# A decoder layer's software pipeline: opening and closing turns written out per engine, and fp32 stages set side by side

## The chip, the cores and the metric

The kernel runs on one core of a Trainium2 chip. A core has five engines that each work through an instruction stream of their own, in order: TensorE (matmuls and transposes), VectorE, ScalarE, GpSimd, and SyncE, which here only issues DMAs. They wait for each other through semaphores. The metric is device time in microseconds (us) from launch to end. In the profile's rows PE is TensorE, DVE is VectorE, ACT is ScalarE and POOL is GpSimd; L656 is line 656 of the kernel before.

## The reference

It is one decoder layer over 32 batches of 256 rows by 256 columns, each with a context of 120 rows. All is fp32.

```
x = LN(x + decay_attention(x))      # 64 channels, scores times a decay mask, no softmax
x = LN(x + xattn(x, context))       # the block below
x = LN(x + ffn(x))                  # 16 blocks of 64 hidden columns; a router keeps the top 4 per row

xattn: h   = LN(causal_self_attention(x) + x) * gamma + beta
       h   = LN(cross_attention(h, context) + h) * gamma + beta
       out = relu(LN(relu(h @ W1 + b1) + h) * gamma + beta)
ffn:   mask = top4(softmax(x @ router_w.T + router_b))
       y    = (relu(x @ w1.T + b1) masked) @ w2.T + b2
```

## The kernel before

**Precision.** Most products run in the format fp32r, as a sum of three: each operand is split into a rounded part (`_hi`) and what the rounding left (`_lo`), and hi times hi, lo times hi and hi times lo are added up in one PSUM bank. ScalarE makes most `_hi` copies out of PSUM, VectorE (for inputs GpSimd) the `_lo` rests. A few stages run in plain fp32 instead: all transposes by TensorE (`x1t`, `zt`, `z3t`, `x2t` of four matmuls, `lt` and `mt` of one), the cross-attention's scores `cs`, and the first eight matmuls of `ctx`.

**Steps.** The work on one batch is cut into named steps, and each engine has a function for each of its own steps. On TensorE, in the order in which one batch goes through them:

- decay attention: `qkv`, `sc`, `ret`, `out1` (bank pA); then the residual's norm `ln1`
- `ctx`, the context's keys and values (bank pV)
- self-attention: `x1t`, `g`, `s` (scores), `v`, `pt` (transposes of the probabilities), `pv`; then `ln2`
- cross-attention: `zt`, `cs`, `cpt`, `cpv` (bank pC); then `ln3`
- the dense layer: `z3t`, `w1` (bank pD); then `ln4`, `x2sum` and `ln5`
- the router: `x2t`, `lg` (logits), `lt` (their transpose), `mt` (the mask's transpose) (bank pE)
- the block FFN: `h0` to `h3` (hidden, banks pH0 and pH1), `y0` and `y1` (the two halves of the output, both in bank pH0); then `ln6` and the store.

A step of the same name on another engine is what that engine does to this stage's data: ScalarE's `zt` copies `hT`, the transposed input of the cross-attention, out of PSUM, which `cs` waits for; ScalarE's `lg` copies the logits' sum into `logit_T`, which `lt` waits for; VectorE's `z3t` makes `z3T_lo`, which `w1` waits for; VectorE's `cpt` makes `prcT_lo`, which `cpv` waits for; VectorE's `h0` to `h3` make `hid_lo`, and its `y1` forms `ysum`, the FFN's output with its residual. `h0` of a batch waits for `ysum` of the batch before, as both use bank pH0; `h1` waits for the `hid_lo` of `h3` of the batch before, `h2` and `h3` for those of `h0` and `h1`. Each norm `ln1` to `ln6` is a chain over three engines: statistics on VectorE (for `ln2` in its step `pv`, for `ln3` in `cpv`, for `ln4` in `w1`, for `ln5` in `x2sum`), four small operations on GpSimd (`norm_scale`, line 447; `small` in the rows), then two activations on ScalarE (`normed`, line 1019). For `ln2`, `ln3` and `ln4` GpSimd also multiplies by gamma and adds beta (`affine`, line 458). GpSimd's `xs` and `cx` make the low parts of the inputs.

**The pipeline.** What is not written in the steps is their order. Each engine has one list in `TURN` of pairs (step, lag): in turn i it does, in the list's order, each step for batch i - lag, if there is such a batch. So a turn holds one step of each kind, each for another batch, and all engines go through their lists in order, whatever is ready. With 32 batches and a largest lag of 6 there are 38 turns.

```
def turn(i, par):
    for name, lag in order:
        b = i - lag
        if not isinstance(b, int) or 0 <= b < NB:
            steps[name](b, (par + lag) % 2)
```

`run` (line 271) writes out turns 0 to 7 one by one, then loops over turns 8 to 31, two per pass, and writes out turns 32 to 37, always by the same cyclic list. In the first turns most steps have no batch yet, and in the last most have none left, so the list shrinks to a few steps with long dependences between them; no other order is made for these ends. SyncE has its own fixed order of loads and stores (line 364). In the first batches some steps of TensorE begin with dummy matmuls (`spin`, line 556), and the weights are prepared inside the steps of batch 0.

## Time and profile before

| | |
|---|---|
| runs | 973.42, 973.45, 974.73 us (median 973.45) |
| the profiled execution | 973.48 us, of which the span from first to last instruction is 971.7 us |
| TensorE busy | 933.7 us of the span, 7692 matmuls |
| VectorE, GpSimd, ScalarE busy | 769.3, 662.6, 647.9 us |
| mean granted clock of TensorE | 0.993 of full speed |

The runs are whole times of the device. The rows below come from the profiled execution, with times counted from the start of its span; its own time is 1.8 us more than the span. A busy time is the sum of an engine's instructions; a matmul's end is modelled, so TensorE's busy time can hold short stalls.

### The profile page before, as it was taken

What the parts mean: (1) busy time and instruction counts of PE and PEld (TensorE: products, weight loads), DVE (VectorE), ACT (ScalarE), POOL (GpSimd) and SP (SyncE); (2) the same over time, 40 slices, a digit from 0 to 9 for tenths busy, and PEclk for the clock granted to TensorE, in tenths of its full rate; (3) what the DMA queues carried; (4) which work ended last, traced back from release to release, by engine and by line L of the source; (5) the groups of instructions that cost most, each with busy time, mean ns of one, the idle gap of its engine ahead of it and who ended that gap; (6) DMA issues with size and microseconds to landing.
All of it is one profiled execution on the core that took longest, in us unless ns stands there. A gap on an engine that the chain in (4) does not pass through costs nothing.

```text
span 971.7 us, 23261 instructions
## 1 busy us (share of the span) xinstructions
PE 933.7 (96%) x7692; PEld 915.5 (94%) x7692; DVE 769.3 (79%) x2166; ACT 647.9 (67%) x1648; POOL 662.6 (68%) x1132
## 2 busy tenths in 40 slices
PE   6887999999999999999999999999999999999886
PEld 4776999999999999999999999999999999999786
DVE  3778888888888888888888888888888888887652
ACT  3656777667676766767776667677766767775542
POOL 6378676776677677667677766777677677766651
PEclk9999999999999999999999999999999999999999
DMA  7400000111110011111100111110011111000000
GB/s 178 142 28 28 28 23 18 38 39 40 37 37 26 11 37 37 37 37 37 37 11 27 37 37 37 37 37 22 16 37 37 37 37 37 11 10 3 11 23 23
DMA packets 41253, 34.73 MB, mean 36 GB/s; under 512 B 12632, under 2 KB 40960, under 8 KB 41216
## 3 DMA queue, kind: packets, MB, share of 16 engines
q1 hardware_dynamic: 41216, 34.26, 11.7%
q8 instruction: 20, 0.33, 0.1%
q14 instruction: 17, 0.14, 0.1%
HBM read 25.84 MB, written 8.39 MB: 35 GB/s over the span
## 4 chain that ended last, share of the span: by engine, by line
PE 88%; POOL 4%; DVE 3%; ACT 2%; DMA 1%; issue 1%; SPq 1%; ACTq 0%; POOLq 0%; DVEq 0%
PE pH L827 18%; PE pH L809 18%; PE pV L544 9%; PE pB L544 8%; PE pA L544 7%; PE pC L544 5%; PE pD L544 4%; PE pH L812 3%; PE pB L697 2%; PE pE L544 2%; PE pC L656 1%; PE pE L656 1%; PE pD L656 1%; PE pB L656 1%; PE pB L704 1%
## 5 line engine op out<-in xcount | busy, mean ns | idle before, releaser
L459 POOL TENSOR_TENSOR work<-work,g_row 128x512 f32<-128x512 f32 x96 | 123.7, 1289 | 126.3 <-ACT work L1023 126.3
L1023 ACT ACTIVATE work<-work,small 128x256 f32<-128x256 f32 x320 | 171.1, 595 | 36.5 <-POOL small L456 36.5
L452 POOL TENSOR_TENSOR small<-small,half 128x2 f32<-128x2 f32 x192 | 139.8, 728 | 15.0
L1134 DVE BATCH_NORM_STATS2 st<-work 128x6 f32<-128x256 f32 x384 | 144.6, 419 | 6.6
L809 PE MATMUL pH<-x2T_hi,w_hi 128*128 128x256 f32 x512 | 145.9, 285 | 2.5 <-DVE work L1305 1.5
L827 PE MATMUL pH<-w_hi,hid_hi 128*128 128x256 f32 x512 | 146.5, 286 | 0.0
L827 PE MATMUL pH<-w_hi,hid_lo 128*128 128x256 f32 x512 | 144.9, 283 | 0.0
L809 PE MATMUL pH<-x2T_lo,w_hi 128*128 128x256 f32 x512 | 144.6, 282 | 0.0
L827 PE MATMUL pH<-w_lo,hid_hi 128*128 128x256 f32 x512 | 144.0, 281 | 0.0
L809 PE MATMUL pH<-x2T_hi,w_lo 128*128 128x256 f32 x512 | 143.9, 281 | 0.0
L809 PEld LDWEIGHTS pH<-x2T_hi,w_hi 128*128 128x128 f32 x512 | 96.7, 189 | 3.3 <-issue 3.3
L827 PEld LDWEIGHTS pH<-w_hi,hid_hi 128*128 128x128 f32 x512 | 96.6, 189 | 0.0
L827 PEld LDWEIGHTS pH<-w_lo,hid_hi 128*128 128x128 f32 x512 | 96.6, 189 | 0.0
L809 PEld LDWEIGHTS pH<-x2T_lo,w_hi 128*128 128x128 f32 x512 | 96.5, 188 | 0.0
L809 PEld LDWEIGHTS pH<-x2T_hi,w_lo 128*128 128x128 f32 x512 | 96.3, 188 | 0.0
L461 POOL TENSOR_TENSOR work<-work,be_row 128x512 f32<-128x512 f32 x64 | 92.7, 1449 | 5.0
L827 PEld LDWEIGHTS pH<-w_hi,hid_lo 128*128 128x128 f32 x512 | 96.0, 187 | 0.0
L1296 DVE SCALAR_TENSOR_TENSOR hid_lo<-pH,hid_hi 128x512 fp32r<-128x512 f32 x128 | 86.2, 686 | 7.7 <-ACT hid_hi L1015 6.9
L1015 ACT ACTIVATE hid_hi<-pH 128x512 fp32r<-128x512 f32 x128 | 75.4, 589 | 9.3 <-PE pH L812 8.5
L1023 ACT ACTIVATE x<-work,small 128x256 f32<-128x256 f32 x64 | 35.0, 595 | 66.8 <-POOL small L456 66.8
L812 PE MATMUL pH<-maskT,expand 128*128 128x256 f32 x256 | 74.7, 292 | 0.0
L450 POOL TENSOR_TENSOR small<-mv,eps_xattn 128x2 f32<-128x2 f32 x96 | 18.9, 196 | 76.3 <-DVE mv L1138 76.3
(238 smaller groups left out, 3093.4 us busy)
## 6 DMA issues: line engine op xcount, KB each, us to landing
xT_sb<-in_xT SPq DMA_DIRECT2D x32, 256.0 KB, 3.0
x_sb<-in_x SPq DMA_DIRECT2D x32, 256.0 KB, 2.7
out<-work SPq DMA_DIRECT2D x32, 256.0 KB, 2.3
ctx_sb<-in_ctxT SPq DMA_DIRECT2D x32, 120.0 KB, 2.1
work<-in_w1T SPq DMA_DIRECT2D x1, 1024.0 KB, 8.7
work<-in_w2T SPq DMA_DIRECT2D x1, 1024.0 KB, 11.2
work<-in_basisT SPq DMA_DIRECT2D x1, 256.0 KB, 3.8
work<-in_WqT SPq DMA_DIRECT2D x1, 256.0 KB, 3.8
```

Source lines behind the costliest of these rows:

```text
L452: pool.tensor_tensor(rstd[k][:, :], ve[k][:, :], half[:, :], ALU.pow).then_inc(s_norm[k], 1)
L459: pool.tensor_tensor(zg[:, :, :], z[:, :, :], each(g_row), ALU.mult).then_inc(s_g, 1)
L461: pool.tensor_tensor(out_t[:, :, :], zg[:, :, :], each(be_row), ALU.add).then_inc(s_b, 1)
L544: mm = pe.matmul(out_ap, lhs, rhs, start=(n == 0), stop=(n == len(terms) - 1))
L656: mm = pe.transpose(bank_ap[:, S * k + P * c:S * k + P * c + P], src[:, c, cols(k)], ident[:, :])
L809: pe.matmul(pH[f % 2][:, cols(n, S)], lhs, rhs, start=(m == 0), stop=False)
L812: mm = pe.matmul(pH[f % 2][:, cols(n, S)], expand[:, c, :], maskT[par][:, :], start=False, stop=True)
L827: mm = pe.matmul(pH[0][:, cols(c, E)], lhs, rhs, start=(n == 0), stop=(n == len(terms) - 1))
L1015: act.activation(hid_hi[:, 2 * f:2 * f + 2, :].rearrange("p a b -> p (a b)"), pH[f % 2][:, :], ACT.Relu).then_inc(s_hhi[f], 1)
L1023: a = act.activation(dst[:, c, :], src[:, c, :], ACT.Identity, scale=rstd[k][:, c:c + 1], bias=shift[k][:, c:c + 1])
L1134: t = dve.bn_stats(st[k][:, c, :], src[:, c, :])
L1296: dve.scalar_tensor_tensor(hid_lo[:, pair, :].rearrange("p a b -> p (a b)"), pH[f % 2][:, :], 0.0, hid_hi[:, pair, :].rearrange("p a b -> ...
```

## The change

No step's work is altered. Three things change in the order in which the engines do the steps:

- **Steady turns.** The lists in `TURN` are new. On TensorE `ctx` now follows `z3t` directly (before, `lg` lay between), `lt` follows `x1t`, `y1` is done before `x1t` and `y0` after `lt`, and some neighbours are swapped (`out1` and `h3`, `h1` and `v`, `x2t` and `pt`). ScalarE's and VectorE's lists begin at another place of the cycle and have some neighbours swapped; GpSimd's list is cut at another place, so its lags grow by one for most steps, and the largest lag is 7.
- **Opening.** What the first six turns did is taken from a list `OPENING` of pairs (step, batch) for each engine. The order in it is written for these turns alone.
- **Closing.** What turns 30 on did is taken from lists `CLOSING`, in the same way.

Between them turns 6 to 9 are written out and turns 10 to 29 looped, by `TURN`. SyncE keeps its order; only its loop begins at turn 10.

The diff, cut: of the long lists the parts nearest to the two ends of the kernel.

```diff
 
 TURN = {
     "tensor": [
-        ("out1", 1), ("h3", 5), ("pv", 2), ("z3t", 3), ("lg", 4), ("ctx", 1), ("lt", 4), ("w1", 3), ("y0", 5),
-        ("x1t", 1), ("y1", 5), ("zt", 2), ("qkv", 0), ("mt", 4), ("cs", 2), ("g", 1), ("h0", 4), ("sc", 0),
-        ("cpt", 2), ("s", 1), ("h1", 4), ("cpv", 2), ("v", 1), ("ret", 0), ("h2", 4), ("x2t", 3), ("pt", 1),
+        ("h3", 5), ("out1", 1), ("pv", 2), ("z3t", 3), ("ctx", 1), ("lg", 4), ("w1", 3), ("y1", 5), ("x1t", 1),
+        ("lt", 4), ("y0", 5), ("zt", 2), ("qkv", 0), ("mt", 4), ("cs", 2), ("g", 1), ("h0", 4), ("sc", 0),
+        ("cpt", 2), ("s", 1), ("v", 1), ("cpv", 2), ("h1", 4), ("ret", 0), ("h2", 4), ("pt", 1), ("x2t", 3),
     ],
     "scalar": [
-        ("ln1", 2), ("lg", 5), ("ctx", 2), ("ln2", 3), ("x1t", 2), ("zt", 3), ("ln4", 4), ("qkv", 1), ("cx", 1),
-        ("mt", 5), ("g", 2), ("cs", 3), ("cpt", 3), ("sc", 1), ("h0", 5), ("vs", 1), ("s", 2), ("h1", 5),
-        ("ln5", 4), ("xs", 0), ("ret", 1), ("v", 2), ("x2t", 4), ("pt", 2), ("ln6", 6), ("ln3", 3), ("h2", 5),
-        ("z3t", 3), ("lt", 4), ("h3", 5),
+        ("zt", 3), ("ln4", 4), ("qkv", 1), ("cx", 1), ("mt", 5), ("g", 2), ("cs", 3), ("cpt", 3), ("sc", 1),
+        ("vs", 1), ("h0", 5), ("s", 2), ("v", 2), ("h1", 5), ("ln5", 4), ("ret", 1), ("pt", 2), ("h2", 5),
+        ("x2t", 4), ("ln3", 3), ("z3t", 3), ("h3", 5), ("xs", 0), ("ln6", 6), ("lt", 4), ("ln1", 1), ("ln2", 2),
+        ("x1t", 1), ("ctx", 1), ("lg", 4),
     ],
     "vector": [
-        ("y1", 5), ("cs", 2), ("qkv", 0), ("g", 1), ("x2sum", 3), ("sc", 0), ("cpt", 2), ("s", 1), ("h0", 4),
-        ("sl", 0), ("cpv", 2), ("ret", 0), ("h1", 4), ("v", 1), ("pt", 1), ("x2t", 3), ("out1", 0), ("z3t", 2),
-        ("h2", 4), ("h3", 4), ("pv", 1), ("lg", 3), ("w1", 2), ("ctx", 0), ("tk", 3), ("x1t", 0),
+        ("z3t", 3), ("pv", 2), ("h3", 5), ("w1", 3), ("lg", 4), ("x1t", 1), ("tk", 4), ("y1", 5), ("ctx", 1),
+        ("cs", 2), ("qkv", 0), ("g", 1), ("x2sum", 3), ("sc", 0), ("cpt", 2), ("s", 1), ("sl", 0), ("h0", 4),
+        ("cpv", 2), ("h1", 4), ("v", 1), ("ret", 0), ("pt", 1), ("h2", 4), ("x2t", 3), ("out1", 0),
     ],
     "gpsimd": [
-        ("ln2", 3), ("x2sum", 4), ("cx", 1), ("y1", 6), ("cpv", 3), ("ln5", 4), ("ln3", 3), ("out1", 1),
-        ("pv", 2), ("xs", 0), ("w1", 3), ("ln4", 3),
+        ("cx", 2), ("y1", 7), ("cpv", 4), ("ln5", 5), ("ln3", 4), ("out1", 2), ("pv", 3), ("xs", 1), ("w1", 4),
+        ("ln4", 4), ("ln2", 3), ("x2sum", 4),
     ],
 }
+
+OPENING = {
+    "tensor": [
+        ("qkv", 0), ("sc", 0), ("ret", 0), ("out1", 0), ("ctx", 0), ("x1t", 0), ("qkv", 1), ("g", 0), ("sc", 1),
+        ("s", 0), ("v", 0), ("ret", 1), ("pt", 0), ("out1", 1), ("pv", 0), ("ctx", 1), ("x1t", 1), ("zt", 0),
+        ("qkv", 2), ("cs", 0), ("g", 1), ("cpt", 0), ("sc", 2), ("s", 1), ("cpv", 0), ("v", 1), ("pt", 1),
+        ("ret", 2), ("out1", 2), ("z3t", 0), ("pv", 1), ("ctx", 2), ("w1", 0), ("x1t", 2), ("zt", 1),
+        ("qkv", 3), ("g", 2), ("cs", 1), ("s", 2), ("sc", 3), ("cpt", 1), ("cpv", 1), ("v", 2), ("ret", 3),
+        ("x2t", 0), ("pt", 2), ("out1", 3), ("z3t", 1), ("pv", 2), ("ctx", 3), ("w1", 1), ("lg", 0), ("x1t", 3),
+        ("lt", 0), ("zt", 2), ("qkv", 4), ("cs", 2), ("mt", 0), ("g", 3), ("h0", 0), ("sc", 4), ("s", 3),
...
+    ],
+    "scalar": [
+        ("xs", 0), ("qkv", 0), ("cx", 0), ("sc", 0), ("vs", 0), ("ret", 0), ("xs", 1), ("ln1", 0), ("x1t", 0),
+        ("cx", 1), ("ctx", 0), ("qkv", 1), ("g", 0), ("vs", 1), ("sc", 1), ("s", 0), ("v", 0), ("ret", 1),
+        ("pt", 0), ("ln1", 1), ("xs", 2), ("cx", 2), ("x1t", 1), ("ln2", 0), ("ctx", 1), ("zt", 0), ("qkv", 2),
+        ("cs", 0), ("g", 1), ("xs", 3), ("cpt", 0), ("sc", 2), ("vs", 2), ("s", 1), ("v", 1), ("ret", 2),
+        ("pt", 1), ("ln3", 0), ("z3t", 0), ("cx", 3), ("ln1", 2), ("ln2", 1), ("x1t", 2), ("zt", 1), ("ln4", 0),
+        ("ctx", 2), ("g", 2), ("qkv", 3), ("cs", 1), ("cpt", 1), ("sc", 3), ("vs", 3), ("s", 2), ("ln5", 0),
+        ("ret", 3), ("v", 2), ("x2t", 0), ("pt", 2), ("ln3", 1), ("z3t", 1), ("ctx", 3), ("xs", 4), ("ln1", 3),
+        ("lt", 0), ("ln2", 2), ("x1t", 3), ("lg", 0), ("zt", 2), ("ln4", 1), ("qkv", 4), ("mt", 0), ("cx", 4),
+        ("g", 3), ("h0", 0), ("cs", 2), ("cpt", 2), ("sc", 4), ("vs", 4), ("s", 3), ("h1", 0), ("ret", 4),
...
+    ],
+    "vector": [
+        ("qkv", 0), ("sc", 0), ("sl", 0), ("ret", 0), ("out1", 0), ("x1t", 0), ("qkv", 1), ("g", 0), ("sc", 1),
+        ("ctx", 0), ("s", 0), ("sl", 1), ("v", 0), ("ret", 1), ("pt", 0), ("out1", 1), ("pv", 0), ("x1t", 1),
+        ("cs", 0), ("ctx", 1), ("qkv", 2), ("g", 1), ("sc", 2), ("cpt", 0), ("sl", 2), ("s", 1), ("cpv", 0),
+        ("v", 1), ("pt", 1), ("ret", 2), ("out1", 2), ("z3t", 0), ("pv", 1), ("w1", 0), ("x1t", 2), ("ctx", 2),
+        ("g", 2), ("cs", 1), ("qkv", 3), ("x2sum", 0), ("sc", 3), ("cpt", 1), ("s", 2), ("sl", 3), ("cpv", 1),
...
+    ],
+    "gpsimd": [
+        ("xs", 0), ("cx", 0), ("out1", 0), ("xs", 1), ("cx", 1), ("out1", 1), ("pv", 0), ("xs", 2), ("ln2", 0),
+        ("cx", 2), ("xs", 3), ("cpv", 0), ("ln3", 0), ("out1", 2), ("pv", 1), ("w1", 0), ("ln4", 0), ("ln2", 1),
+        ("x2sum", 0), ("cx", 3), ("cpv", 1), ("ln5", 0), ("ln3", 1), ("out1", 3), ("pv", 2), ("xs", 4),
+        ("w1", 1), ("ln4", 1), ("ln2", 2), ("x2sum", 1),
+    ],
+}
+
+CLOSING = {
+    "tensor": [
...
+        ("pv", 30), ("z3t", 29), ("ctx", 31), ("lg", 28), ("w1", 29), ("y1", 27), ("lt", 28), ("x1t", 31),
+        ("y0", 27), ("zt", 30), ("mt", 28), ("g", 31), ("cs", 30), ("h0", 28), ("s", 31), ("cpt", 30),
+        ("v", 31), ("cpv", 30), ("pt", 31), ("h1", 28), ("h2", 28), ("x2t", 29), ("h3", 28), ("z3t", 30),
+        ("pv", 31), ("lg", 29), ("w1", 30), ("y1", 28), ("lt", 29), ("zt", 31), ("y0", 28), ("cs", 31),
+        ("mt", 29), ("h0", 29), ("cpt", 31), ("h1", 29), ("cpv", 31), ("h2", 29), ("x2t", 30), ("h3", 29),
+        ("z3t", 31), ("lg", 30), ("w1", 31), ("lt", 30), ("y1", 29), ("y0", 29), ("mt", 30), ("h0", 30),
+        ("h1", 30), ("h2", 30), ("x2t", 31), ("h3", 30), ("lg", 31), ("y1", 30), ("lt", 31), ("y0", 30),
+        ("mt", 31), ("h0", 31), ("h1", 31), ("h2", 31), ("h3", 31), ("y0", 31), ("y1", 31),
+    ],
+    "scalar": [
...
+        ("lg", 28), ("ln4", 29), ("zt", 30), ("g", 31), ("mt", 28), ("cs", 30), ("cpt", 30), ("h0", 28),
+        ("s", 31), ("pt", 31), ("ln5", 29), ("v", 31), ("h1", 28), ("h2", 28), ("x2t", 29), ("ln3", 30),
+        ("z3t", 30), ("ln6", 27), ("lt", 29), ("h3", 28), ("ln2", 31), ("lg", 29), ("zt", 31), ("ln4", 30),
+        ("mt", 29), ("cs", 31), ("cpt", 31), ("h0", 29), ("ln5", 30), ("h1", 29), ("h2", 29), ("ln3", 31),
+        ("x2t", 30), ("z3t", 31), ("h3", 29), ("lt", 30), ("ln6", 28), ("lg", 30), ("ln4", 31), ("mt", 30),
+        ("h0", 30), ("h1", 30), ("ln5", 31), ("h2", 30), ("x2t", 31), ("h3", 30), ("lt", 31), ("lg", 31),
+        ("ln6", 29), ("mt", 31), ("h0", 31), ("h1", 31), ("h2", 31), ("ln6", 30), ("h3", 31), ("ln6", 31),
+    ],
+    "vector": [
...
+        ("s", 31), ("cpt", 30), ("h0", 28), ("cpv", 30), ("v", 31), ("pt", 31), ("h1", 28), ("x2t", 29),
+        ("h2", 28), ("z3t", 30), ("pv", 31), ("h3", 28), ("w1", 30), ("lg", 29), ("tk", 29), ("y1", 28),
+        ("cs", 31), ("x2sum", 30), ("cpt", 31), ("h0", 29), ("cpv", 31), ("h1", 29), ("h2", 29), ("x2t", 30),
+        ("z3t", 31), ("h3", 29), ("w1", 31), ("lg", 30), ("tk", 30), ("y1", 29), ("x2sum", 31), ("h0", 30),
+        ("h1", 30), ("h2", 30), ("x2t", 31), ("h3", 30), ("lg", 31), ("tk", 31), ("y1", 30), ("h0", 31),
+        ("h1", 31), ("h2", 31), ("h3", 31), ("y1", 31),
+    ],
+    "gpsimd": [
...
+        ("y1", 27), ("ln3", 30), ("ln5", 29), ("pv", 31), ("w1", 30), ("ln4", 30), ("ln2", 31), ("x2sum", 30),
+        ("cpv", 31), ("y1", 28), ("ln3", 31), ("ln5", 30), ("w1", 31), ("ln4", 31), ("y1", 29), ("x2sum", 31),
+        ("y1", 30), ("ln5", 31), ("y1", 31),
+    ],
+}
+
+OPENING_TURNS, CLOSING_TURNS = 6, 2
...
         def run(eng, order, steps):
 
             def turn(i, par):
-                for name, lag in order:
+                for name, lag in TURN[order]:
                     b = i - lag
                     if not isinstance(b, int) or 0 <= b < NB:
                         steps[name](b, (par + lag) % 2)
 
+            for name, b in OPENING[order]:
+                steps[name](b, b % 2)
             first = LAG + 2 + LAG % 2
-            for i in range(first):
+            for i in range(OPENING_TURNS, first):
                 turn(i, i % 2)
-            with eng.Fori(first, NB - 1, 2) as i:
+            with eng.Fori(first, NB - CLOSING_TURNS - 1, 2) as i:
                 turn(i, 0)
                 turn(i + 1, 1)
-            for i in range(NB, NB + LAG):
-                turn(i, i % 2)
+            for name, b in CLOSING[order]:
+                steps[name](b, b % 2)
 
...
-            run(pool, TURN["gpsimd"], dict(
+            run(pool, "gpsimd", dict(
                 xs=xs, cx=cx, out1=out1, pv=pv, ln2=ln2, cpv=cpv, ln3=ln3, w1=w1, ln4=ln4, x2sum=x2sum, ln5=ln5,
                 y1=y))
...
```

## Rows read from the trace of the kernel before

**Rows 1.** The page's busy times: engine, us busy (share of span), instructions.

```profile
PE 933.7 (96%) x7692; PEld 915.5 (94%) x7692; DVE 769.3 (79%) x2166; ACT 647.9 (67%) x1648; POOL 662.6 (68%) x1132
```

**Rows 2.** Stretches: from:to, us, busy us (xN) PE PEld DVE ACT POOL, PEclk, DMA, GB/s.

```profile
31.00:97.00 66.00, 53.94 (x381) 47.59 (x380) 49.00 (x134) 42.40 (x106) 45.74 (x70) 0.97 0.12 36
...
129.00:885.00 756.00, 756.00 (x6395) 752.67 (x6394) 634.70 (x1803) 531.91 (x1367) 537.57 (x916) 1.00 0.10 31
885.00:964.50 79.50, 69.99 (x563) 67.03 (x561) 44.44 (x123) 37.16 (x88) 39.15 (x67) 1.00 0.04 15
```

**Rows 3.** The chain of waits in a steady turn: start, us, what.

```profile
481.28 1.60 PE pV L544 x14
...
484.40 2.88 PE pH L827 x24
487.27 0.44 PE pB L656 x4
487.71 2.88 PE pH L827 x24
```

**Rows 4.** TensorE's timeline at the same place: start, us, instruction.

```profile
487.11 0.60 PE L656 MATMUL pB<-ident,x 128*128 128x128 f32 x4
487.47 0.37 PE L827 MATMUL pH<-w_hi,hid_hi 128*128 128x256 f32 x1
487.67 0.28 PE L827 MATMUL pH<-w_lo,hid_hi 128*128 128x256 f32 x1
```

**Rows 5.** VectorE's timeline in the same turn; in brackets the idle time before.

```profile
481.47 0.69 DVE L1128 TENSOR_TENSOR z3T_lo<-pD,z3T_hi 128x512 fp32r<-128x512 f32 x1 [0.65 <-ACT z3T_hi L883]
```

**Rows 6.** TensorE's waits, 880 to 966 us: us in total, times, longest.

```profile
PE pE L782 <- ACT logit_T L990: 2.5, 3, 0.8
PE pC L544 <- DVE prcT_lo L1186: 2.2, 1, 2.2
PE pC L544 <- ACT work L965: 2.0, 2, 1.0
PE pH L809 <- DVE work L1305: 1.5, 2, 0.8
PE pH L809 <- DVE hid_lo L1296: 0.9, 2, 0.6
```

**Rows 7.** Timelines of TensorE (one row) and ScalarE, 20 to 23 us.

```profile
20.63 0.27 PE L626 MATMUL pA<-dsc_lo,v_both 128*128 128x128 f32 x1
...
21.97 0.63 ACT L902 ACTIVATE x_hi<-xT_sb 128x512 fp32r<-128x512 f32 x1 [3.49 <-DMA xT_sb<-in_xT]
22.50 0.37 ACT L908 ACTIVATE ret_sums<-pA 128x256 fp32r<-128x256 f32 x1
```

**Rows 8.** GpSimd's timeline in the opening.

```profile
61.84 0.20 POOL L450 TENSOR_TENSOR small<-mv,eps_xattn 128x2 f32<-128x2 f32 x1 [2.75 <-DVE mv L1138]
...
70.75 1.78 POOL L466 TENSOR_TENSOR x_lo<-xT_sb,x_hi 128x512 fp32r<-128x512 f32 x1
```

**Rows 9.** The chain of waits in the closing: start, us, what.

```profile
904.64 5.75 PE pH L827 x48
910.40 0.45 PE pC L656 x4
...
911.89 0.98 ACT work L1023 x2
...
915.63 1.76 DVE work L1263
...
918.82 0.95 PE pC L544 x6
...
926.90 1.48 PE pD L544 x12
...
936.39 0.70 DVE work L1263
...
940.95 0.66 PE pE L656 x4
```

More of the change, by code:

```diff
@@ L829, in output @@
                 return step
-            run(pe, TURN["tensor"], dict(
+            run(pe, "tensor", dict(
                 qkv=qkv, sc=sc, ret=ret_, out1=out1, ctx=ctx_, x1t=x1t, g=g, v=v, s=s_, pt=pt, pv=pv, zt=zt,
@@ L1050, in ln6 @@
                 normed(6, o_sb[par], ysum, b)
-            run(act, TURN["scalar"], dict(
+            run(act, "scalar", dict(
                 xs=xs, vs=vs, sc=sc, ln1=ln1, ln2=ln2, ln3=ln3, ln4=ln4, ln5=ln5, ln6=ln6,
@@ L1306, in y @@
                 stats(6, ysum, s["ysum"], b)
-            run(dve, TURN["vector"], dict(
+            run(dve, "vector", dict(
                 qkv=qkv, sl=sl, ret=ret_, ctx=ctx_, g=g, v=v, pt=pt, cpt=cpt, sc=sc, out1=out1, x1t=x1t, s=s_, pv=pv,
```

45 rows, old and new, of tables (CLOSING, OPENING) are left out of this document.

## Prediction

> **What bounds the kernel now.** I read the page's busy times first, then the span in stretches, then the chain of waits, then TensorE's waits at both ends. TensorE is busy 96% of the span and no other engine over 79% [rows 1]: it is the bound, and what can be won is the time in which it stands. Where it stands is seen by stretch: from 129 to 885 us it is busy in every microsecond, and the 6395 matmuls there are 26.9 turns of 238, so a turn takes 28.1 us [rows 2]. In the opening, 31 to 97 us, it stands 12.1 of 66 us (and part of its busy time there is dummy matmuls, `spin`); in the closing, 885 to 964.5 us, 9.5 of 79.5 [rows 2]. The change is therefore worth what it saves in these two stretches, plus or minus what it does to a steady turn, which stands some 27 times.
>
> **What the change removes, adds and moves.** No instruction is added or removed. Counted over the lists, each engine's opening holds exactly the steps of its own new turns 0 to 5, and each closing those of turns 30 on. SyncE's queue keeps its order; its waits on `x1p`, `xl`, `ctx_mm` and `ln6` find them no later. So only waits change.
>
> *Steady turn: fp32 stages side by side.* Plain fp32 stages are the transposes, `cs` and the first half of `ctx`. The new order pairs `z3t` with `ctx` and `x1t` with `lt`, two switches from fp32 to fp32r fewer per turn. What a switch costs, the trace tells two ways. By starts, the first fp32r matmul behind four transposes is 0.20 us ahead of the next, where its like in a run of 24 take 0.12 [rows 3, 4]: 0.08 a switch. By ends, `y0` takes 2.88 us for 24, `x1t` 0.44 for 4 and `y1` right behind it 2.88 again, as if nothing came before [rows 3]: the 0.08 is only taken out of the last transpose's record. A fixed cost per run of fp32 would also show between a run of 4 and one of 8: `ctx` is 14 matmuls in 1.60 us, less 6 of 0.12 leaves 0.88 for 8, 0.11 each, just what the run of 4 gives [rows 3]. I take zero; the two decimals leave 0.03 a switch, 2 x 0.03 x 27 = 1.6 us, as the bound of this reading.
>
> *Steady turn: new waits.* With each step at its duration from the trace I laid the new cyclic orders over one turn. GpSimd's is the old one, only cut elsewhere. ScalarE and VectorE swap neighbours. The tightest product for TensorE is `z3T_lo`, which `w1` needs: now VectorE is done with it at 482.16 [rows 5] and `ctx` ends at 482.88 [rows 3], so TensorE comes over 0.7 us later. After, `ctx` (1.60) and `lg` (0.48) still lie between `z3t` and `w1`, only `lt` (0.11) has left: the slack stays near 0.7. Next come `hid_lo` of `h1` before `h3` (0.8) and of `h0` before `h2` (0.9). Steady turns: 0, bounds -1.6 and, if that slack of 0.7 is misjudged by half a microsecond in each, +13.
>
> *Closing.* TensorE's recorded waits here are 2.5 for `logit_T`, 2.2 for `prcT_lo`, 2.0 for `hT` (the ACT work of line 965), 1.5 for `ysum` (VectorE line 1305) and 0.9 for `hid_lo` [rows 6].
> 1. Up to the end of `w1(30)`, at 904.64 [rows 9]. `cs(30)` stood 1.0 for `hT` with only `mt` before it; now `g(31)`, 12 matmuls of 0.12, lies between. `lt(29)` stood 0.8; now the 2.9 us of `y1(28)` stand before it. With two restarts of the array, and less 0.3 for a new wait of `h3(28)` behind VectorE's `v(31)` and `pt(31)`: -2.1.
> 2. `cpv(31)`. The old chain ran `y0,y1` 5.75, `zt(31)` at 910.40, `hT`, `ln4(30)` at 911.89, VectorE's `x2sum(30)` at 915.63, `prcT_lo`, `cpv(31)` at 918.82: 14.2 after `w1(30)` [rows 9]. Now `zt(31)` comes between the `y` halves, at +3.2 (held by `ln2(31)`, not +5.76). But ScalarE has `lg(29)` before `zt(31)`, and its logits come from VectorE only behind `w1(30)`, at +4.0: `lg` to 4.5, `hT` to 5.5, `ln4` to 6.6, GpSimd 2.6 to 9.2, `x2sum` and its statistics to 12.1, `prcT_lo` to 12.5. That is -1.7.
>    In this chain `x2sum(30)` took 1.76 us, while `x2sum(31)` with GpSimd idle took 0.70 [rows 9]. GpSimd starts `ln2(31)` right behind `ln4(30)` in both orders, so I keep 1.76. The Trainium skill ("SBUF — State Buffer", the section on its two separate sides) says that VectorE with two SBUF inputs and GpSimd share a port pair that whichever starts first holds for its whole instruction. The trace agrees, the 1.06 more being what was left of GpSimd's pass; had VectorE got there first, the sum would end 1.06 us lower.
> 3. From `cpv(31)` to the end of `w1(31)`, at 928.38: a chain through `csum`, `ln3` and `z3T`, whose links stay. `h3(29)` no longer sets its pace and `lt(30)` moves behind `w1(31)`: -0.6. One step is put behind another that waits: ScalarE's `x2t(30)` behind `ln3(31)`; that delays `lg(30)` to just before `w1(31)` can start, so at no cost.
> 4. `w1(31)` to `x2t(31)`: 12.57 before (928.38 to 940.95 [rows 9]), again a chain (`fsum`, `ln4`, `x2sum`, `ln5`); -0.2.
> 5. `lt(31)` moves from before `y(30)` to between its halves: -1.0 with the restart.
> The 1.5 for `ysum` stays: both halves of `y` fill one bank, and `h0` waits for its release in any order. Sum -5.6. Bounds: 0 if the queues give it all back, and 9.5 - 1.5 = 8.0 if every other wait went.
>
> *Opening.* First, ScalarE's old list had `xs(1)` ahead of `ret(0)`: it waited 3.49 us for `xT` of batch 1, to 21.97, and copied `ret_sums` at 22.50, though TensorE had finished `ret(0)` by 20.90 [rows 7]. The new list has `ret(0)` first, and nothing else feeds `out1(0)`: -1.6, and the weights' rounding, GpSimd's norm and `ln1(0)` all follow it. Second, `v(0)` goes ahead of `ret(1)`, in time in which ScalarE stood: -0.5 at `pv(0)`. Third, `xs(2)`, `cx(2)` and `x1t(1)` now stand before `ln2(0)`, which `zt(0)` waits for: +0.5. Fourth, GpSimd stood 2.75 us to 61.84 and then was the bound; `xs(3)`, 1.78 us of that run at 70.75 [rows 8], moves into the gap. But the next link then waits for VectorE's `w1(0)` statistics, so of 1.78 about 0.4 is kept. Fifth, before `zt(2)` ScalarE now does `x1t(3)` and `lg(0)` ahead of `hT`: +0.3. Sum -1.7. Bounds: 0, and 1.6 + 0.5 + 1.8 = 3.9 with no giving back.
>
> **Sum.** -5.6 - 1.7 + 0 = -7.3 from the profiled execution's 973.48 (971.7 of span and 1.8 around it). The median of the runs, 973.45, is 0.03 away, nothing beside the rest. Predicted: 966.2 us.
>
> **The rivals.**
> - *Switches do cost.* If the 0.08 of [rows 4] is real time, two a turn over 27 turns are 4.3 us more: 961.9. For it: the row itself. Against: the ends [rows 3], and 4 and 8 giving one price. 0.12.
> - *One end only.* A late link eats the closing's or the opening's gain: in the closing the chain of point 2 is the one that is not slack, and `ln2(31)` or `lg(29)` late by 1.7 makes it the old one; the links behind it then keep most of their old waits. -2 to -4: 969.5 to 971.4, centre 970.5. For it: the chains of points 3 and 4 barely move, so the closing is bounded by latency as much as by TensorE. 0.16.
> - *No change.* TensorE's waits only change place: within 1.95 us of 973.45. For it: 12.1 us of opening is largely a chain of one batch through all engines, which no order shortens. 0.08.
> - *Slower: a new wait in each steady turn.* Place: `w1` waiting for `z3T_lo`, because VectorE comes late from `out1`'s statistics, which now stand just ahead of it. Price: 27 times the wait; from 0.27 us a turn it eats the 7.3, and 0.5 gives 979.7. Against: slack of 0.7 by my reckoning. 0.06.
>
> **How the numbers follow.** The forecast has 0.58; its own range is 963.5 to 969.4 (opening 0 to -3, closing -4 to -7). Two tenths of a per cent, 1.95 us, is about what a measurement of this kernel tells from none. Faster is the forecast, the first and the second rival, 0.86; same 0.08; slower 0.06. The range that leaves out 2 in 10 runs from the first rival's 961.9, less half a microsecond, to the second's top: 961.4 to 971.2.
>
> **What would show it.** Right: the fully busy stretch still at 28.1 us a turn; ScalarE's `ret_sums` of batch 0 near 21 us; TensorE saturated some 1.7 us earlier; no `logit_T` wait and at most a small `hT` wait in the closing, `prcT_lo` near 1 us, `ysum` still 1.5; TensorE's idle time down from 38 to near 31 us. Wrong: a turn under 28.0 (switches cost) or over 28.3 with a wait named (`z3T_lo`, `hid_lo`); a closing whose waits have the old sum under new names.

## The result and the profile after

The changed kernel takes 972.44 us (median of 17 runs, 968.25 to 975.07), the kernel before beside it 973.93 (972.66 to 975.34). The ratio is 0.9983, 95% interval 0.9976 to 0.9991: about 1.7 us faster. Forecast were 7.3 us. The profiled execution took 973.6 us, with a span of 971.9 (before 971.7), so this one execution shows none of the gain; the parts below are read from it and from a second trace of the same kernel.

The page's busy times after (against [rows 1]):

```profile
PE 937.9 (97%) x7692; PEld 917.9 (94%) x7692; DVE 779.5 (80%) x2166; ACT 648.9 (67%) x1648; POOL 660.3 (68%) x1132
```

The same stretches as in [rows 2]:

```profile
31.00:97.00 66.00, 52.83 (x355) 47.58 (x354) 46.71 (x119) 38.69 (x96) 42.35 (x64) 0.90 0.11 33
...
129.00:885.00 756.00, 755.30 (x6376) 750.46 (x6375) 642.50 (x1797) 532.00 (x1367) 536.68 (x913) 1.00 0.10 31
885.00:964.50 79.50, 74.93 (x604) 71.85 (x602) 47.70 (x137) 40.20 (x95) 40.30 (x71) 1.00 0.04 14
```

In the closing TensorE now stands (is idle) 4.6 us instead of 9.5. In the opening it stands 13.2 us instead of 12.1 [rows 2], gets through 355 matmuls instead of 381, and its mean clock is 0.90 instead of 0.97. The steady turns are as full as before but for 0.7 us. Over the whole span the idle time falls from 38.0 to 34.0 us, but the same 7692 matmuls are busy 4.2 us longer (in the second trace 35.3 us idle and 0.1 longer busy).

A sharper reading is by step: the start of one and the same TensorE step in the trace of before, less its start in another trace. Positive is sooner. `qkv(0)` is the first step, g(5) the first at which the steady turns are full; "end" is the difference of the spans. The kernels are those of the experiments below.

| kernel | qkv(0) | g(0) | w1(0) | w1(1) | g(5) | g(28) | w1(31) | end |
|---|---|---|---|---|---|---|---|---|
| after | -1.6 | +2.2 | -2.0 | -2.9 | -3.9 | -4.5 | -1.2 | -0.2 |
| after, second trace (5) | -0.4 | +3.5 | +0.2 | -0.5 | -1.5 | -1.7 | +1.6 | +2.6 |
| opening in the old order (1) | -1.6 | -0.2 | +1.4 | -1.5 | -2.2 | -2.5 | +0.9 | +1.9 |
| closing in the old order (2) | -1.8 | +1.9 | -1.4 | -2.0 | -3.0 | -3.5 | -6.4 | -6.4 |
| dummies at 57 us (4) | -0.5 | +3.3 | +2.3 | -0.3 | -1.4 | -2.2 | +1.0 | +2.1 |
| `s(1)` ahead of `sl(2)` (3) | -0.8 | +2.8 | +1.2 | +0.8 | -0.3 | -1.2 | +2.1 | +3.1 |
| `xs(3)` late (6) | -0.2 | +3.7 | +1.3 | +0.4 | -0.5 | -0.7 | +2.6 | +3.6 |
| `x1t(4)` between the `y` halves (7) | -3.1 | -0.2 | -1.5 | -1.9 | -3.1 | -4.0 | -0.7 | +0.3 |
| branch moved (8) | -0.2 | +3.7 | +0.1 | -0.8 | -1.8 | -2.0 | +1.3 | +2.2 |
| last turn in steady order (10) | -3.3 | +0.2 | -2.7 | -3.1 | -4.1 | -4.3 | -1.1 | -0.1 |
| 3 and 6 both (9) | -0.3 | +2.4 | +3.3 | +0.7 | -0.3 | -0.8 | +2.5 | +3.5 |
| both, `xs(1)` first (14) | -3.8 | -1.2 | -1.8 | -3.0 | -4.0 | -4.4 | -1.1 | 0.0 |
| both, `x2sum(2)` late (13) | -0.4 | +3.6 | +2.9 | +1.9 | +0.4 | +0.2 | +3.5 | +4.6 |
| `x2sum(0)` behind `cpt(1)` (11) | -0.7 | +3.3 | +0.1 | -3.5 | -4.4 | -4.7 | -1.4 | -0.3 |

So the start of the kernel is won, the rest of the opening loses more than that, steady turns keep what there is, and the closing gives 4.3 us back. The two traces of the same kernel differ by 2.3 us at g(5); verdicts are therefore taken from the timed ratios and the traces say only where.

Half of that difference is there before any step whose order was changed. `qkv(0)` begins at 11.0 us before and, in the five traces whose steps are alike up to `w1(0)` (the two after and those of runs 7, 8 and 10), at 11.1 to 14.2. In two of the five the eight matmuls that build a weight ahead of it take 1.57 us, and the span is 969.1 and 969.4; in the other three they take 2.93, and it is 971.4 to 971.9. TensorE's timeline, the second trace first, then the first:

```profile
7.76 1.57 PE L664 MATMUL pA<-work 128*128 128x192 f32 x8 [1.70 <-DMA work<-in_ocT]
6.99 2.93 PE L664 MATMUL pA<-work 128*128 128x192 f32 x8 [0.90 <-DMA work<-in_ocT]
```

Why they take longer is not shown (the granted clock reads 1.00 from 7 to 9 us in both). The new order passes a late start on: `out1(0)` follows `qkv(0)` by 9.3 to 10.4 us in all five. The old order takes part of it up, as ScalarE's `xs(1)` there waits for its transfer until 22 us (21.97 before, 22.13 in run 1): the trace of run 1, whose start has the old order, begins 1.6 us later than before and comes to `out1(0)` only 0.2 later.

Where the opening loses is seen at 57 us. TensorE's timeline after; it ends `v(1)` and stands for `pt(1)`:

```profile
57.23 0.28 PE L664 MATMUL pV<-Wv_hi,x1T_both 128*128 128x256 f32 x1
60.16 0.90 PE L824 MATMUL pB<-ident,pr 128*128 128x128 f32 x3 [2.64 <-ACT pr L1062]
```

VectorE's timeline after, in front of that; `nmax` is the maximum that ScalarE's `pr` needs:

```profile
55.09 2.79 DVE L1278 TENSOR_TENSOR dsc_lo<-dsc,dsc_hi 128x384 fp32r<-128x384 f32 x1 [0.26 <-ACT dsc_hi L1003]
57.80 0.28 DVE L1280 TENSOR_TENSOR v_both<-pA,v_both 128x128 fp32r<-128x128 f32 x1
...
58.65 0.41 DVE L1328 TENSOR_REDUCE nmax<-pB 128x1 f32<-128x256 f32 x1
```

GpSimd's timeline after (the weights' low parts of `cx(2)`, then `xs(3)`):

```profile
53.66 2.55 POOL L606 TENSOR_TENSOR w_lo<-work,w_hi 128x512 fp32r<-128x512 f32 x2
56.18 1.28 POOL L586 TENSOR_TENSOR x_lo<-xT_sb,x_hi 128x512 fp32r<-128x512 f32 x1
```

And the same place before, VectorE's timeline:

```profile
57.92 0.41 DVE L1208 TENSOR_REDUCE nmax<-pB 128x1 f32<-128x256 f32 x1
58.25 1.25 DVE L1158 TENSOR_TENSOR dsc_lo<-dsc,dsc_hi 128x384 fp32r<-128x384 f32 x1
```

Before, VectorE took the maxima of `s(1)` first and `dsc_lo` (step `sl(2)`) behind them. After, `sl(2)` stands ahead, and its `dsc_lo`, 0.55 us where GpSimd is idle (run 9), ends 0.42 us after GpSimd's gapless run of `w_lo` and `x_lo` (57.46): 2.79 us, all of it in front of the softmax. Then the clock falls to half (stretches of 3 us after, columns as in [rows 2]):

```profile
57.00:60.00 3.00, 0.51 (x5) 0.31 (x3) 2.93 (x8) 0.84 (x4) 0.46 (x1) 0.93 0.00 0
60.00:63.00 3.00, 2.60 (x9) 1.89 (x9) 1.73 (x7) 1.75 (x7) 1.29 (x4) 0.50 0.00 0
...
66.00:69.00 3.00, 3.00 (x16) 3.00 (x15) 2.56 (x9) 0.60 (x1) 2.41 (x6) 0.50 0.58 174
```

### The profile page after: what moved, and what is told of

Its sections match the earlier page's. It is cut to its first block and busy times, and to the rows that moved or that the text cites. A ratio compares the mean times of both kernels' runs of the same rounds, so it can differ in the third digit from the quotient of the medians.

```text
span 971.9 us, 23048 instructions
## 1 busy us (share of the span) xinstructions
PE 937.9 (97%) x7692; PEld 917.9 (94%) x7692; DVE 779.5 (80%) x2166; ACT 648.9 (67%) x1648; POOL 660.3 (68%) x1132
## 5 line engine op out<-in xcount | busy, mean ns | idle before, releaser
L1143 ACT ACTIVATE work<-work,small 128x256 f32<-128x256 f32 x320 | 174.2, 596 | 46.4 <-POOL small L576 46.2
L929 PE MATMUL pH<-x2T_hi,w_hi 128*128 128x256 f32 x512 | 148.5, 290 | 2.6 <-DVE work L1425 1.5
L572 POOL TENSOR_TENSOR small<-small,half 128x2 f32<-128x2 f32 x192 | 135.1, 704 | 15.0
L1085 ACT ACTIVATE work<-pC,be_col,g_col 128x256 f32<-128x256 f32 x64 | 32.6, 561 | 50.8 <-PE pC L776 50.8
```

Of the source, the lines that this page charges most:

```text
L572: pool.tensor_tensor(rstd[k][:, :], ve[k][:, :], half[:, :], ALU.pow).then_inc(s_norm[k], 1)
L929: pe.matmul(pH[f % 2][:, cols(n, S)], lhs, rhs, start=(m == 0), stop=False)
L1085: a = act.activation(hT[:, k, :], pC[:, S * k:S * k + S], ACT.Identity, scale=g_col[:, k:k + 1], bias=be_col[:, k:k + 1])
L1143: a = act.activation(dst[:, c, :], src[:, c, :], ACT.Identity, scale=rstd[k][:, c:c + 1], bias=shift[k][:, c:c + 1])
```

## The experiments

Two theories were set against each other at first: *the stand* (TensorE's 2.64 us at 57 us and the half clock behind it are the price) and *the rest* (one batch's chain through all engines sets the opening, and a stand taken away only moves). Each kernel is the changed one with the edit shown; ratios are to the kernel before on the same chip.

**1. Opening in the old order.** In `OPENING` each engine's steps in the order of the old `TURN`, the sets unchanged; of the four lists two places:

```diff
 # ScalarE
-("ret", 0), ("xs", 1), ("ln1", 0), ("x1t", 0), ("cx", 1), ("ctx", 0), ("qkv", 1),
+("xs", 1), ("ret", 0), ("ln1", 0), ("ctx", 0), ("x1t", 0), ("qkv", 1), ("cx", 1),
...
 # VectorE
-("sl", 2), ("s", 1), ("cpv", 0), ("v", 1), ("pt", 1), ("ret", 2),
+("s", 1), ("sl", 2), ("cpv", 0), ("ret", 2), ("v", 1), ("pt", 1),
```

> The changed kernel with one thing undone: each engine does the steps of its opening list in the order of the kernel before; steady lists and closing stay new. The changed kernel's median is 972.4, before's 973.9. By its trace TensorE comes to the steady turns 3.9 us later than before and gains 4.3 in the closing. Both theories below (the stand at 57.5 us; the rest of the opening's order) put the loss into the opening list, so both expect 968.5 here (967.5 to 969.5), steady turns reached as early as before within a microsecond. If the list of the opening is not to blame (a seam between lists, or steady turns), the time stays near 972; if the opening gained the 1.7 us that was forecast, it is 974.

971.08 us, ratio 0.9965 (0.9951 to 0.9979). Better than the change by 0.0018, with intervals that just overlap; so the new opening order costs, but by half of what was expected. By the table the old order loses at the start what the new one wins there, and 1.2 us go between g(4) and g(5) here too; at that place this kernel stands for another thing, the FFN's `hid_lo`:

```profile
141.44 0.36 PE L939 MATMUL pH<-x2T_hi,w_hi 128*128 128x256 f32 x1 [0.81 <-DVE hid_lo L1426]
```

**2. Closing in the old order.** In `CLOSING` likewise; one place on TensorE:

```diff
-("w1", 30), ("y1", 28), ("lt", 29), ("zt", 31), ("y0", 28), ("cs", 31), ("mt", 29),
+("lt", 29), ("w1", 30), ("y0", 28), ("y1", 28), ("zt", 31), ("mt", 29), ("cs", 31),
```

> The changed kernel with the closing lists put into the order of the kernel before; opening and steady lists stay new. By the two traces the closing gave back 4.3 us, so 976.7 (975.7 to 978). If the closing's gain was only work shifted to the end (the old order has the same latency at its end), it is under 974.5.

981.36 us, ratio 1.0071 (1.0057 to 1.0085): 3.4 us above the expected range. The old order behind the new steady lists loses 2.9 us more from g(28) to w1(31) (table). It isn't the old closing, then: the run shows that the closing's order matters behind the new lists, and what the new one gave against the kernel before is read from the traces.

**3. One move on VectorE.**

```diff
-("sl", 2), ("s", 1)
+("s", 1), ("sl", 2)
```

> The changed kernel with one move in VectorE's opening list: s of batch 1 (the softmax's maxima, which pt(1) waits for) ahead of sl of batch 2 (whose dsc_lo took 2.79 us while GpSimd ran) instead of behind it. Theory of the stand: TensorE stood 2.64 us at 57.5 us because of this, and the clock then fell to half for 9.6 us; with the move the stand is under 1 us, no half clock from 60 to 69 us, and the time 968.5 to 970. Theory of the rest: one batch's latency through all engines sets the opening, the stand only moves to the next wait; time 971.5 to 972.5.

971.14 us, ratio 0.9969 (0.9956 to 0.9981). `pt(1)` no longer stands; TensorE is 3 us sooner at w1(0) than in the first trace after, 1 us than in the second. Alone the move is not clear of the change's 0.9976 to 0.9991.

**4. Dummies in the stand.**

```diff
 def pt(b, par):
+    spin(b, {1: 10})
     after(pe, s["ssum"], b + 1)
```

> The changed kernel plus ten dummy matmuls on TensorE ahead of pt of batch 1, which fill its stand of 2.64 us at 57.5 us with activity (no result uses them); every wait stays. Theory of the stand: most of its price is the half clock behind it; with the dummies the clock stays full from 60 to 69 us, the wait itself stays, and the time falls by 2 to 3.5 us, to 969 to 970.5. Theory of the rest: chains through the other engines set the pace there, full clock or half, and the time stays within 0.7 us of 972.4.

972.57 us, ratio 0.9981 (0.9971 to 0.9991): nothing. The dummies themselves hold nothing up: `pt(1)` still waits 0.35 us for `pr` behind them. And the clock did stay up:

```profile
60.00:63.00 3.00, 1.36 (x8) 0.77 (x8) 1.56 (x4) 2.11 (x5) 1.53 (x5) 1.00 0.00 0
...
81.00:84.00 3.00, 2.97 (x14) 2.97 (x15) 2.93 (x8) 2.31 (x8) 2.84 (x6) 0.50 0.00 0
```

TensorE was 2.1 us sooner at w1(0) than in the second trace after, and 0.2 at w1(1). In between it stood for `prcT_lo`, in the timeline of this kernel

```profile
81.03 0.58 PE L664 MATMUL pC<-Vc_hi,prcT_hi 120*128 120x256 f32 x1 [2.65 <-DVE prcT_lo L1307]
```

behind VectorE's `x2sum(0)`, which came sooner too and met GpSimd at work: 1.81 us here,

```profile
77.33 1.81 DVE L1384 SCALAR_TENSOR_TENSOR work<-work 128x512 f32<-128x512 f32 x1
```

0.69 in the second trace after:

```profile
78.77 0.69 DVE L1383 SCALAR_TENSOR_TENSOR work<-work 128x512 f32<-128x512 f32 x1
```

So the half clock is no price of its own here: what full clock gains is given back at the next link of VectorE's chain. That is the theory of the rest, with VectorE as the place.

**5. The change again**, without an edit, beside 6 to 8.

> The changed kernel once more, unaltered, beside the other three. Its ratio to the kernel before was 0.9983. Its 17 earlier runs lie 6.8 us apart (968.25 to 975.07), the kernel before's 2.7, and the granted clock goes with the time (0.996 in the fastest run, 0.991 in the profiled one). Theory of the stand: the spread comes from how long the clock stays down in the opening, so this trace's half clock from 60 to 69 us may be shorter or longer, and the time goes with it, about 1 us for 2 us of half clock. Theory of the rest: the half clock is no part of the price, and the time does not go with its length.

971.81 us, 0.9983 (0.9969 to 0.9998), 12 runs from 968.55 to 975.98. The spread is the kernel's own. This trace is 2.8 us shorter than the first, and its half clock lasts from 60.5 to 67.3 us instead of 59.6 to 69.8. That fits the theory of the stand in kind, but of the 2.3 us at w1(0) 1.4 are there at g(0), ahead of the stand.

**6. `xs(3)` late on GpSimd.**

```diff
-("cx", 2), ("xs", 3), ("cpv", 0), ("ln3", 0), ("out1", 2), ("pv", 1), ("w1", 0)
+("cx", 2), ("cpv", 0), ("ln3", 0), ("out1", 2), ("pv", 1), ("xs", 3), ("w1", 0)
```

> The changed kernel with one move in GpSimd's opening list: xs of batch 3 (1.28 us) behind pv of batch 1, where the kernel before had it, instead of right behind cx of batch 2. VectorE's dsc_lo of batch 2 started at 55.09 us and ended at 57.88, while GpSimd worked without a gap to 57.46. If it was held by GpSimd's run (both read two operands from SBUF), it ends 1.3 us sooner, the stand of 2.64 us before pt(1) shrinks to about 1.3, and with less half clock the time is 970.5 to 971.5. If dsc_lo's 2.79 us has another cause, its length stays and the time is 972.4 or, GpSimd being fuller later, up to 973.5.

970.06 us, 0.9968 (0.9956 to 0.9980). As expected `dsc_lo` is 1.2 us shorter, in VectorE's timeline

```profile
53.58 1.53 DVE L1288 TENSOR_TENSOR dsc_lo<-dsc,dsc_hi 128x384 fp32r<-128x384 f32 x1 [0.26 <-ACT dsc_hi L1013]
```

and TensorE's stand falls from 2.64 us to 1.40 with it (by its ratio this move alone is not clear of the change either):

```profile
57.39 0.55 PE L834 MATMUL pB<-ident,pr 128*128 128x128 f32 x3 [1.40 <-ACT pr L1072]
```

**7. `x1t(4)` between the `y` halves on TensorE.**

```diff
-("y0", 0), ("y1", 0), ("x1t", 4)
+("y0", 0), ("x1t", 4), ("y1", 0)
```

> The changed kernel with one move in TensorE's opening list: x1t of batch 4 between y0 and y1 of batch 0, as in the steady turns, instead of behind both. Between g(4) and g(5), where the opening's lists pass into the steady ones, TensorE loses another 1.4 us against the kernel before (stands of 0.21 for G_lo, 0.35 for prcT_lo, and v(4) in 2.02 us instead of 1.42). If that is because x1t, zt, qkv, g and cs come in one block behind both y halves and VectorE and ScalarE can't follow, then with 2.9 us more for x1T these stands go and the time falls by 1.0 to 1.4, to 971.0 to 971.4. If the seam between the lists itself is the cause (VectorE and ScalarE behind by their order), it stays 972.4.

972.32 us, 0.9986 (0.9975 to 0.9998): no difference; the theory of the late `x1t` fell. Its trace shows another thing at 57 us, where its steps are still those of the change. GpSimd's run is gapless as before, but `dsc_lo` ends 0.42 us after the last `w_lo` (58.56), and it is `x_lo` that takes longer (VectorE's and GpSimd's timelines):

```profile
57.45 1.53 DVE L1288 TENSOR_TENSOR dsc_lo<-dsc,dsc_hi 128x384 fp32r<-128x384 f32 x1 [0.26 <-ACT dsc_hi L1013]
58.53 1.60 POOL L596 TENSOR_TENSOR x_lo<-xT_sb,x_hi 128x512 fp32r<-128x512 f32 x1
```

TensorE then stands 1.38 us for `pt(1)` instead of 2.64. In the seven other traces with this order there `dsc_lo` takes 2.77 to 2.79 us. What decides which of the two goes first is not shown.

**8. The loop's branch moved**, TensorE's sequence unchanged (the ends of `OPENING` and `CLOSING` follow).

```diff
 "tensor": [
-    ("h3", 5), ("out1", 1), ...
+    ("out1", 1), ...
-    ("pt", 1), ("x2t", 3),
+    ("pt", 1), ("x2t", 3), ("h3", 4),
```

> The changed kernel with the same sequence of steps on every engine; only the place of TensorE's loop branch moves, from between x2t (four plain fp32 transposes) and h3 to between h3 and out1. In the changed kernel's trace each pass of the loop is 0.08 us longer than two turns of the kernel before (all of it at the branch: 0.41 us from x2t to h3 there, 0.35 where no branch lies between), 0.7 us over ten passes. If the branch behind the short transposes is the cause, the steady turns come to 28.14 again and the time falls by 0.7, to 971.7. If the pairing of the fp32 stages costs it, wherever the branch is, it stays 972.4, with 0.08 a pass still there.

971.13 us, 0.9976 (0.9961 to 0.9990), not told from the change beside it. From g(8) to g(27) this kernel and the change's second trace both lose 0.3 us against before: a pass of two turns takes 56.32 us in both, 56.36 in the change's first trace and 56.29 before. The branch isn't the cause.

**9. Both moves.** The edits of 3 and 6 together.

> The changed kernel with two opening moves at once: VectorE's s of batch 1 ahead of its sl of batch 2, and GpSimd's xs of batch 3 behind pv of batch 1. Alone the first gave a ratio to the kernel before of 0.9969 and the second 0.9968, where the unaltered change has 0.9983. Theory of VectorE's chain: the opening from 55 to 81 us is one chain through VectorE's list, and both moves cut the same two places of it (dsc_lo from 2.8 to 1.5 us, and out of the way of pt(1)), so together they give some 2 us, ratio 0.996 to 0.9965. Theory of the stand and its clock: one move alone takes the stand of 2.64 us mostly away, so the second adds nothing, ratio 0.9969.

969.91 us, ratio 0.9955 (0.9942 to 0.9968), clear of the change's 0.9976 to 0.9991: the two moves are worth 0.0028, 2.7 us. VectorE's timeline shows both places put right:

```profile
55.83 0.41 DVE L1338 TENSOR_REDUCE nmax<-pB 128x1 f32<-128x256 f32 x1
56.16 0.55 DVE L1288 TENSOR_TENSOR dsc_lo<-dsc,dsc_hi 128x384 fp32r<-128x384 f32 x1
```

**10. The last turn of TensorE's opening in steady order.**

```diff
-("qkv", 5), ("g", 4), ("cs", 3), ("mt", 1), ("h0", 1), ("sc", 5), ("s", 4), ("cpt", 3)
+("qkv", 5), ("mt", 1), ("cs", 3), ("g", 4), ("h0", 1), ("sc", 5), ("cpt", 3), ("s", 4)
```

> The changed kernel with the last turn of TensorE's opening list put into the order of the steady turns: mt(1) and cs(3) ahead of g(4), cpt(3) ahead of s(4). Every version so far loses 1.3 to 1.7 us against the kernel before between g(4) and g(5), where it stands for G_lo and prcT_lo. If that is because s(4) comes there right behind g(4) and cs(3) behind it, the 1.4 us come back: ratio 0.9969. If VectorE and ScalarE are late there by their own lists, TensorE only stands elsewhere and the ratio stays 0.998.

973.15 us, 0.9981 (0.9972 to 0.9990): no gain; `prcT_lo` is still late by 0.4 there.

**11. `x2sum(0)` behind `cpt(1)` on VectorE.**

```diff
-("qkv", 3), ("x2sum", 0), ("sc", 3), ("cpt", 1), ("s", 2)
+("qkv", 3), ("sc", 3), ("cpt", 1), ("x2sum", 0), ("s", 2)
```

> The changed kernel with one move in VectorE's opening list: x2sum of batch 0, which waits for GpSimd's affine of ln4, behind cpt of batch 1 instead of ahead of sc(3) and cpt(1). TensorE stands 1.54 us for prcT_lo of batch 1 near 81 us, in the kernel before 1.21. Theory of VectorE's chain: prcT_lo comes 1.7 us sooner (x2sum and its statistics take that long), the stand goes, and TensorE is about 1 us earlier from there on: ratio 0.997 to 0.9975. If the stand only moves on to ret(3) or z3t(1), which need the steps behind it, the ratio stays 0.998.

974.09 us, 1.0004 (0.9992 to 1.0016): 2 us slower than the change. The stand for `prcT_lo` shrank to 0.93, as meant, but the step that was put back stands ahead of others: the maxima of `s(2)` come behind it on VectorE, with them ScalarE's whole list, and TensorE waits for `ln3(1)`, where the change's first trace had 1.13:

```profile
90.08 0.66 PE L786 MATMUL pD<-ident,work 128*128 128x128 f32 x4 [2.62 <-ACT work L1153]
```

**12. All four moves.** The edits of 3, 6, 10 and 11.

> The changed kernel with all four opening moves of the other three kernels of this set. If the losses of the opening add up as the steps show (dsc_lo and s 2 us, x2sum 1, last turn 1.4), the ratio is 0.9945 (968.5 against 973.9), and the steady turns are reached as early as in the kernel before or up to 1 us earlier. If each gain is eaten by the next wait, as in the run with dummy matmuls, it is no better than 0.9965.

972.33 us, 0.9987 (0.9976 to 0.9998). The gains expected don't add up: number 11's move, which alone costs 0.0021, takes away most of the 0.0028 of number 9's two.

**13. Both moves and `x2sum(2)` late on VectorE.** To the edits of 9:

```diff
-("x2sum", 2), ("sc", 5), ("cpt", 3), ("s", 4)
+("sc", 5), ("cpt", 3), ("x2sum", 2), ("s", 4)
```

> The changed kernel with the two opening moves that gave the ratio 0.9955 (s of batch 1 ahead of sl of batch 2, GpSimd's xs of batch 3 behind pv of batch 1), and a third one: VectorE's x2sum of batch 2, which took 1.79 us near 134 us in the changed kernel while GpSimd ran, behind cpt of batch 3 instead of ahead of sc(5). It is the place where every version loses 1.3 to 1.7 us between g(4) and g(5). If VectorE's lateness at prcT_lo and dsc there is x2sum's doing, the loss halves at least and the ratio is 0.9942 to 0.9948. If it is passed on to the next link (as with x2sum of batch 0, which cost 2 us), the ratio is 0.9955 or above.

968.95 us, 0.9955 (0.9941 to 0.9969): by ratio the same as number 9. With 9 it is the best version here, 0.45% under the kernel before.

**14. Both moves, and `xs(1)` ahead of `ret(0)` on ScalarE again.** To the edits of 9:

```diff
-("ret", 0), ("xs", 1)
+("xs", 1), ("ret", 0)
```

> The kernel with the two opening moves (ratio 0.9955), but ScalarE's xs of batch 1 put back ahead of ret of batch 0, as in the kernel before. The forecast gave 1.6 us to this swap. If a gain at the start lasts to the steady turns, it is lost here: ratio 0.997. If the opening's later chain eats what is gained at its start, TensorE comes to g(0) and g(1) some 2 us later and to the steady turns at the same time: ratio 0.9955 to 0.996.

972.29 us, 0.9982 (0.9973 to 0.9991), clear of number 9's interval: 0.0027, 2.6 us, lost again. The swap at the start lasts. The old picture is in ScalarE's timeline of run 1, whose order is the same there:

```profile
22.13 0.63 ACT L1032 ACTIVATE x_hi<-xT_sb 128x512 fp32r<-128x512 f32 x1 [2.87 <-DMA xT_sb<-in_xT]
22.66 0.36 ACT L1038 ACTIVATE ret_sums<-pA 128x256 fp32r<-128x256 f32 x1
```

This kernel's own trace does not have it. It began late (`qkv(0)` at 14.7 us); `x_hi` ran without a wait, and `ret_sums` waited for TensorE:

```profile
21.90 0.62 ACT L1032 ACTIVATE x_hi<-xT_sb 128x512 fp32r<-128x512 f32 x1
24.18 0.39 ACT L1038 ACTIVATE ret_sums<-pA 128x256 fp32r<-128x256 f32 x1 [1.66 <-PE pA L756]
```

In such an execution the swap gains nothing at this place, and the g(0) of this row of the table tells the late start; the 2.6 us are what the runs give, early and late ones together.

**15. Both moves, and dummies in the second stand.** To the edits of 9:

```diff
 def cpv(b, par):
+    spin(b, {1: 10})
     after(pe, s["prcTl"], b + 1)
```

> The kernel with the two opening moves (ratio 0.9955) plus ten dummy matmuls ahead of cpv of batch 1, where TensorE stands 2.63 us for prcT_lo at 80 us and the clock then is at half to about 85 us. If the half clock there is a price of its own, it is some 1.5 to 2 us (3.9 us of half clock): ratio 0.9938. If, as with the dummies at 57 us, the chain through VectorE and ScalarE sets the pace behind it too, the ratio stays 0.9955 within 0.0008.

970.41 us, 0.9965 (0.9952 to 0.9978): no gain, the expected 0.9938 is excluded. But its trace is no test of the clock. `prcT_lo` is there at 82.37 us, the ten dummies run until 84.66 and so hold `cpv(1)` back, and the clock is at half during them (VectorE's and TensorE's timelines, and a stretch of 1 us):

```profile
81.95 0.42 DVE L1317 TENSOR_TENSOR prcT_lo<-pC,prcT_hi 120x256 fp32r<-120x256 f32 x1
81.15 3.51 PE L690 MATMUL pH<-ident_r 128*128 128x512 f32 x10
84.50 0.28 PE L674 MATMUL pC<-Vc_hi,prcT_hi 120*128 120x256 f32 x1
82.00:83.00 1.00, 1.00 (x3) 0.72 (x3) 0.97 (x4) 0.66 (x2) 0.84 (x3) 0.50 0.00 0
```

That full clock buys nothing is shown by number 4 alone.

## Why the prediction was wrong

**What bounds, and the steady turns: right.** The turn is 28.18 and 28.16 us in the two traces, 28.14 before; no wait for `z3T_lo` appears, and the switches' rival (a faster turn) is out; g(5) to g(28) moves by 0.7 us in one trace and 0.2 in the other, to the slow side. The only waits from 129 to 885 us lie at the seam to the opening's lists (TensorE's waits after; us in total, times, longest):

```profile
PE pC L664 <- DVE prcT_lo L1306: 0.4, 1, 0.4
PE pB L810 <- DVE G_lo L1248: 0.2, 1, 0.2
```

**The closing: right in kind, 4.3 instead of 5.6.** TensorE's waits from 880 us on, after:

```profile
PE pH L929 <- DVE work L1425: 1.5, 2, 0.8
PE pH L929 <- DVE hid_lo L1416: 0.9, 2, 0.7
PE pC L776 <- ACT work L1143: 0.7, 1, 0.7
PE pE L664 <- DVE x2T_lo L1248: 0.5, 1, 0.5
PE pE L776 <- ACT work L1143: 0.2, 1, 0.2
```

Those for `logit_T`, `prcT_lo` and ScalarE's `hT` of [rows 6] are gone; the 0.7 on bank pC is `zt(31)` for `ln2(31)`, as point 2 has it, and `ysum` kept its 1.5. By the points: up to w1(30) 1.5 (forecast 2.1), to cpv(31) 1.8 (1.7), to w1(31) 0.0 (0.6), to x2t(31) 0.0 (0.2), `lt(31)` between the `y` halves 1.1 (1.0). Point 1 came out 0.6 short, as much as it had added for two restarts of the array without a row for them. The links of points 3 and 4 did not shorten, so their 0.6 and 0.2 did not come: counted from the first matmul of each step, 7.9 us from cpv(31) to w1(31) and 14.3 on to x2t(31), before and after. The chain of waits after (its rows, as those of [rows 9], can begin behind a step's first matmul):

```profile
920.07 0.61 PE pC L664 x4
...
927.92 1.69 PE pD L664 x12
...
942.21 0.66 PE pE L776 x4
```

**The opening: the step that failed.** Its first point held, and was worth more than its 1.6: `ret_sums` of batch 0 is copied at 20.80, and run 14 puts the swap at 2.6 us.

```profile
20.80 0.38 ACT L1028 ACTIVATE ret_sums<-pA 128x256 fp32r<-128x256 f32 x1 [1.26 <-PE pA L746]
```

The fourth point failed, with its sign: `xs(3)` in GpSimd's gap was booked as 0.4 gained. The gap was idle on GpSimd, but VectorE needed the time: `dsc_lo` wanted its operands there and waited for GpSimd's run to end (2.79 us, against 1.53 in run 6, which moved `xs(3)` out of its way, and 0.55 in run 9, where GpSimd was done). The Trainium skill ("SBUF — State Buffer", the section on its two separate sides), which the prediction used for `x2sum` in the closing alone, says of VectorE with two SBUF inputs and a GpSimd instruction that reads SBUF that the one that starts first holds the shared ports for its whole instruction. The traces agree in that `dsc_lo` ends 0.42 us after a GpSimd instruction has ended; but in seven of the eight traces with this order it waited through a second one that followed without a gap, and in run 7's it did not.

And one edit was missing from the five points: VectorE's `sl(2)` set ahead of `s(1)`, which put that wait in front of the softmax. Together the two cost 2.7 us (run 9). The lower bound of the opening, 0, had no ground: no point was priced as a loss beyond 0.5, and the points weigh changes of order in ScalarE's and GpSimd's lists alone, none behind `zt(2)`.

In time, as an estimate from traces (the closing) and runs (the rest): 4.3 from the closing and 2.6 from the start, less 2.7 for the two moves, make 4.2. The remaining 2.5 to the measured 1.7 were placed in part only. 1.2 to 1.3 of them lie between g(4) and g(5), the seam to the steady lists (read from runs 1 and 10, where the steps ahead of g are those of before), and every version has such a loss there. Three moves (runs 7, 10, 13) did not take that away, so its cause stays open. Late starts may be another part: the prediction read one trace of the kernel before, which began early, and what a late start costs that kernel is not shown. The second, third and fifth points of the opening were not tried alone.

**The rivals.** "No change" has the number, as 972.44 us lies within its 1.95 of 973.45, but not the mechanism: the opening's order is worth 2.6 us one way (run 14) and 2.7 the other (run 9), and the closing gave 4.3. By mechanism "one end only" came nearest: the closing's gain held, the opening's didn't. Its range, 969.5 to 971.4, was missed, since its floor was that an end gives nothing; that an end gets slower was in none of them.
